# Max passes of a graph kernel: two steps per load request for two of the streams

## The diff under test

One request now loads two steps. Each of the two streams has two buffers of two steps (1 MB each) in place of three of one. The source one-hots of steps k+2 and k+3 are asked for at even k, at the same condition as step k+2's were; the destination rows of steps k+3 and k+4 at odd k, at the same condition as step k+3's were. A pass begins with two requests of 1 MB for destination rows in place of three of 512 KB, and the first source request behind them is of 1 MB too.

```diff
-            index_rows = [sb(f"dst_rows{i}", [P, CHUNK], I16, own) for i in range(3)]
-            source = [sb(f"source{i}", [P, CHUNK], BF16, own) for i in range(3)]
+            index_rows = [sb(f"dst_rows{i}", [P, 2, CHUNK], I16, own) for i in range(2)]
+            source = [sb(f"source{i}", [P, 2, CHUNK], BF16, own) for i in range(2)]
...
-            def load_index(sp, k, index_in):
-                sp.dma_start(index_rows[k % 3][:, :], step_row(step_dst_dram, k % STEPS1)).then_inc(index_in[k % 3], 16)
-
-            def index_loads(k):
-                return len([j for j in range(AHEAD, k + 1) if j % 3 == k % 3])
-
-            def load_source(sp, k, source_in):
-                sp.dma_start(source[k % 3][:, :], source_dram[k]).then_inc(source_in[k % 3], 16)
+            PAIRS1 = STEPS1 // 2
+
+            def load_index(sp, j, index_in):
+                of_pair = step_dst_dram[j % PAIRS1 * 2:j % PAIRS1 * 2 + 2].rearrange("k q s -> (k q s)")
+                sp.dma_start(index_rows[j % 2][:, :, :].rearrange("p k s -> p (k s)"), of_pair.partition_broadcast(P)).then_inc(index_in[j % 2], 16)
+
+            def index_loads(j):
+                return len([i for i in range(1, j + 1) if i % 2 == j % 2])
+
+            def load_source(sp, j, source_in):
+                sp.dma_start(source[j % 2][:, :, :], source_dram[2 * j:2 * j + 2].rearrange("k p s -> p k s")).then_inc(source_in[j % 2], 16)
...
-                nc.vector.tensor_scalar(hot[k % 2][b][:, :], index_rows[k % 3][:, :], node_f[:, b:b + 1], None, ALU.is_equal).then_inc(hot_ready, 1)
+                nc.vector.tensor_scalar(hot[k % 2][b][:, :], index_rows[k // 2 % 2][:, k % 2, :], node_f[:, b:b + 1], None, ALU.is_equal).then_inc(hot_ready, 1)
...
                     @block.sync
...
-                        for k in range(AHEAD, AHEAD + 3):
-                            load_index(sp, k, index_in)
+                        for j in (1, 2):
+                            load_index(sp, j, index_in)
                         for k in range(STEPS1 + 2):
-                            if k + 2 < STEPS1:
-                                if k:
+                            j, late = divmod(k, 2)
+                            if not late and j + 1 < PAIRS1:
+                                if j:
                                     sp.wait_ge(tile_done, k * QUADS)
-                                load_source(sp, k + 2, source_in)
-                            if AHEAD + 3 <= k + 3 < STEPS1 + AHEAD:
+                                load_source(sp, j + 1, source_in)
+                            if late and j + 2 <= PAIRS1 and j >= 1:
                                 sp.wait_ge(hot_ready, (k - AHEAD + 1) * DST_BLOCKS)
-                                load_index(sp, k + 3, index_in)
+                                load_index(sp, j + 2, index_in)
...
                         sp.wait_ge(complete, BUCKETS)
+                        load_source(sp, 0, source_in)
                         for k in range(AHEAD):
-                            load_source(sp, k, source_in)
                             load_factor(sp, k, factor_in)
```

More of the change, by code:

```diff
@@ L1289, in program, with source_loads @@
             AHEAD = 2
-            def load_index(sp, k, index_in):
-                sp.dma_start(index_rows[k % 3][:, :], step_row(step_dst_dram, k % STEPS1)).then_inc(index_in[k % 3], 16)
-            def index_loads(k):
-                return len([j for j in range(AHEAD, k + 1) if j % 3 == k % 3])
-            def load_source(sp, k, source_in):
-                sp.dma_start(source[k % 3][:, :], source_dram[k]).then_inc(source_in[k % 3], 16)
+            PAIRS1 = STEPS1 // 2
[6 more added lines that the diff above has]
+                sp.dma_start(source[j % 2][:, :, :], source_dram[2 * j:2 * j + 2].rearrange("k p s -> p k s")).then_inc(source_in[j % 2], 16)
+            def source_loads(j):
+                return len([i for i in range(1, j + 1) if i % 2 == j % 2])
             def load_factor(sp, k, factor_in):
@@ L1303, in make_hot @@
             def make_hot(k, b, hot_ready):
-                nc.vector.tensor_scalar(hot[k % 2][b][:, :], index_rows[k % 3][:, :], node_f[:, b:b + 1], None, ALU.is_equal).then_inc(hot_ready, 1)
+                nc.vector.tensor_scalar(hot[k % 2][b][:, :], index_rows[k // 2 % 2][:, k % 2, :], node_f[:, b:b + 1], None, ALU.is_equal).then_inc(hot_ready, 1)
             def loads_before(k):
                 return k // 3 + (0 if k % 3 < AHEAD else 1)
-            with phase("index_in0", "index_in1", "index_in2", "source_in0", "source_in1", "factor_in0", "factor_in1", "hot_ready",
+            with phase("index_in0", "index_in1", "source_in0", "source_in1", "factor_in0", "factor_in1", "hot_ready",
                        "lane_ready", "vec") as (
-                    block, index_in0, index_in1, index_in2, source_in0, source_in1, factor_in0, factor_in1, hot_ready, lane_ready, vec):
-                index_in = (index_in0, index_in1, index_in2)
+                    block, index_in0, index_in1, source_in0, source_in1, factor_in0, factor_in1, hot_ready, lane_ready, vec):
+                index_in = (index_in0, index_in1)
                 @block.gpsimd
@@ L1320, in _ @@
                 def _(sp):
+                    load_index(sp, PAIRS1, index_in)
+                    load_source(sp, 0, (source_in0, source_in1))
                     for k in range(AHEAD):
-                        load_index(sp, STEPS1 + k, index_in)
-                    for k in range(AHEAD):
-                        load_source(sp, k, (source_in0, source_in1))
                         load_factor(sp, k, (factor_in0, factor_in1))
-                    for sem in (source_in0, source_in1, factor_in0, factor_in1):
+                    for sem in (source_in0, factor_in0, factor_in1):
                         sp.wait_ge(sem, 16)
@@ L1334, in _ @@
                         link(nc.vector.tensor_scalar(pick[:, q, :], pick[:, 0, :], float(q * D + D - 1), None, ALU.is_equal))
+                    dve.wait_ge(index_in[PAIRS1 % 2], 16)
                     for k in range(STEPS1, STEPS1 + AHEAD):
-                        dve.wait_ge(index_in[k % 3], 16)
                         for b in range(DST_BLOCKS):
@@ L1340, in program @@
             with nc.Fori(0, 10):
-                with phase("vec", "index_in0", "index_in1", "index_in2", "source_in0", "source_in1", "source_in2", "factor_in0", "factor_in1", "factor_in2",
+                with phase("vec", "index_in0", "index_in1", "source_in0", "source_in1", "factor_in0", "factor_in1", "factor_in2",
                            "hot_ready", "tile_done", "tile_moved", "sum_done", "risen_ready", "best_ready", "turned_ready",
                            "stored0", "stored1", "stored2", "landed", "complete", "picked", "ends_in0", "ends_in1", "ends_in2", "ends_in3", "ends_in4") as (
-                        block, vec, index_in0, index_in1, index_in2, source_in0, source_in1, source_in2, factor_in0, factor_in1, factor_in2,
+                        block, vec, index_in0, index_in1, source_in0, source_in1, factor_in0, factor_in1, factor_in2,
                         hot_ready, tile_done, tile_moved, sum_done, risen_ready, best_ready, turned_ready,
                         stored0, stored1, stored2, landed, complete, picked, ends_in0, ends_in1, ends_in2, ends_in3, ends_in4):
-                    index_in, source_in = (index_in0, index_in1, index_in2), (source_in0, source_in1, source_in2)
+                    index_in, source_in = (index_in0, index_in1), (source_in0, source_in1)
                     factor_in, stored = (factor_in0, factor_in1, factor_in2), (stored0, stored1, stored2)
@@ L1377, in _ @@
                         sp.wait_ge(complete, BUCKETS)
+                        load_source(sp, 0, source_in)
                         for k in range(AHEAD):
-                            load_source(sp, k, source_in)
                             load_factor(sp, k, factor_in)
+                        sp.wait_ge(source_in[0], 16 * len(range(0, PAIRS1, 2)))
                         for i in range(AHEAD):
-                            sp.wait_ge(source_in[i], 16 * len(range(i, STEPS1, 3)))
                             sp.wait_ge(factor_in[i], 16 * len(range(i, STEPS1, 3)))
@@ L1436, in gather @@
                             if not q and k >= AHEAD:
-                                pe.wait_ge(source_in[k % 3], 16 * loads_before(k))
+                                pe.wait_ge(source_in[k // 2 % 2], 16 * source_loads(k // 2))
                             for j in range(SUBS):
                                 at = q * TILE + j * P
-                                last = nc.tensor.matmul(acc[n % 3][:, TILE + j * P:TILE + (j + 1) * P], blocks[DST_BLOCKS + j], source[k % 3][:, at:at + P],
+                                last = nc.tensor.matmul(acc[n % 3][:, TILE + j * P:TILE + (j + 1) * P], blocks[DST_BLOCKS + j], source[k // 2 % 2][:, k % 2, at:at + P],
```

(2 more changed lines are left out.)

## The program it belongs to

```python
def _L1_gnn_ref(signal, weights, edge_src, edge_dst, itr):
    n = signal.shape[0]
    sqrt_w = jnp.sqrt(weights)[:, None]

    def step(f, _):
        up = jnp.maximum(f[edge_dst] - f[edge_src], 0.0) * sqrt_w
        inf_norm = jax.ops.segment_max(up, edge_src, num_segments=n)
        inf_norm = jnp.maximum(inf_norm, 0.0)
        return (f + inf_norm, None)
    out, _ = jax.lax.scan(step, signal, None, length=itr)
    return out
...
x = _layernorm(x + _L0_gnn_ref(x, src, dst), axis=-1)
x = _layernorm(x + _L1_gnn_ref(x, edge_weight, src, dst, 10), axis=-1)
x = _layernorm(x + _L2_gnn_ref(x, edge_index, edge_weight, ...), axis=-1)
x = _layernorm(x + _L3_gnn_ref(x, edge_index, edge_attr_4, ...), axis=-1)
```

## Where the time went without the edit

| | us |
|---|---|
| time, median of 3 | 8545.18 |
| profiled execution, span | 9645.6 |
| VectorE busy in it | 6440.4 (67%) |
| TensorE busy (matmuls) | 6273.8 (65%) |
| ScalarE busy | 3431.2 (36%) |
| DMA, mean rate over the span | 152 GB/s |

### Its profile

How to read it: one execution, slowest core, us unless ns; L and a number is a source line. 1 busy time by engine, 2 the same in 40 slices (tenths; PEclk the granted TensorE clock), 3 DMA queues, 4 the chain that set the end, 5 groups by cost and what they waited for, 6 DMA issues and landing times. The chain is left out here.

```text
span 9645.6 us, 139593 instructions
## 1 busy us (share of the span) xinstructions
PE 6273.8 (65%) x41922; PEld 3098.2 (32%) x41922; DVE 6440.4 (67%) x10345; ACT 3431.2 (36%) x4321; POOL 3064.4 (32%) x2943
## 2 busy tenths in 40 slices
PE   3100120028797879788797988797788989365565
PEld 2100120013343434343343434343344545222222
DVE  8864560017687778787787888787888989433333
ACT  0000000002255545455455555554544444132233
POOL 0047527740032323232332323233300000555553
PEclk9999985559998989898998999898999999677777
DMA  2000001028676667666676766676676767101100
GB/s 83 3 13 1 5 22 25 11 83 294 222 233 205 217 199 231 196 216 212 196 230 204 230 212 224 201 231 202 202 270 231 292 233 292 33 21 22 22 22 24
DMA packets 527099, 1462.21 MB, mean 152 GB/s; under 512 B 118865, under 2 KB 154361, under 8 KB 496390
## 3 DMA queue, kind: packets, MB, share of 16 engines
q1 hardware_dynamic: 275360, 1119.95, 34.4%
q10 hardware_dynamic: 157440, 298.89, 8.8%
q0 software_dynamic: 93568, 33.84, 2.8%
HBM read 1160.35 MB, written 292.22 MB: 151 GB/s over the span
## 5 line engine op out<-in xcount | busy, mean ns | idle before, releaser
L1429 PE MATMUL acc<-dst_hot,parts 128*128 128x512 bf16 x11600 | 3023.5, 388 | 605.8 <-issue 408.5
L1488 ACT ACTIVATE parts_out<-acc 96x1024 bf16<-96x1024 f32 x2320 | 2342.9, 1020 | 2033.1 <-PE acc L1440 1743.4
L1392 POOL DMA_INDIRECT group_best<-best_dram,best_row x1250 | 1363.5, 1091 | 3024.5 <-SPq L1356 2711.2
L1304 DVE TENSOR_SCALAR dst_hot<-dst_rows,node_f 128x2048 bf16<-128x2048 int16 x2910 | 2052.6, 740 | 257.9 <-PE acc L1440 190.5
L1429 PEld LDWEIGHTS acc<-dst_hot,parts 128*128 x11600 | 1056.0, 98 | 1892.8 <-issue 816.9
L914 POOL DMA_INDIRECT gathered<-table_dram,source_index x719 | 730.3, 1016 | 1795.7 <-POOLq L158 1294.9
L309 POOL DMA_INDIRECT got<-edges_dram,record_index x928 | 940.5, 1013 | 860.1 <-DVEq L777 548.9
L1440 PE MATMUL acc<-source,parts 128*128 128x128 bf16 x9280 | 924.3, 223 | 6.7 <-issue 4.0
L1440 PEld LDWEIGHTS acc<-source,parts 128*128 x9280 | 642.9, 99 | 637.5 <-issue 366.0
L1511 DVE SCALAR_TENSOR_TENSOR risen<-rise,factor 128x512 f32<-128x512 f32 x580 | 401.0, 691 | 511.7 <-PE rise L1452 268.5
L1517 DVE TENSOR_TENSOR_SCAN best<-joined,best,risen 128x512 f32<-128x512 uint8 x570 | 728.6, 1278 | 0.7
(11 more groups left out here) (376 smaller groups left out, 7986.3 us busy)
## 6 DMA issues: line engine op xcount, KB each, us to landing
dst_rows<-step_dst_dram SPq DMA_DIRECT2D x582, 512.0 KB, 4.7
source<-source_dram SPq DMA_DIRECT2D x582, 512.0 KB, 8.0
dst_kept_in<-dst_hot_dram SPq DMA_DIRECT2D x174, 1280.0 KB, 5.7
best_dram<-best_out ACTq DMA_DIRECT2D x580, 256.0 KB
factor<-step_weight_dram ACTq DMA_DIRECT2D x560, 256.0 KB
sources<-source_dram SPq DMA_DIRECT2D x174, 512.0 KB, 6.6
dst_hot_dram<-dst_kept SPq DMA_DIRECT2D x58, 1280.0 KB
src_rows<-step_src_dram SPq DMA_DIRECT2D x58, 512.0 KB
```

The lines of the kernel that those rows point to most:

```text
L1304: nc.vector.tensor_scalar(hot[k % 2][b][:, :], index_rows[k % 3][:, :], node_f[:, b:b + 1], None, ALU.is_equal).then_inc(hot_ready, 1)
L1392: pool.indirect_dma_start(group_best[:, g, h, :], None, best_dram, bass.IndirectOffsetOnAxis(ap=best_row[:, i:i + 1], axis=0)).then_inc(en ...
L1429: nc.tensor.matmul(acc[n % 3][:, 0:TILE], blocks[b], hot[k % 2][b][:, q * TILE:(q + 1) * TILE], start=(b == 0), stop=(b == DST_BLOCKS - 1))
L1488: act.activation(moved[n % (2 * QUADS)][:, :], acc[n % 3][0:SPLIT, :], ACT.Copy).then_inc(tile_moved, 1)
```

## Expected

The prediction took TensorE and VectorE, waiting for each other, to bound the passes, with loads off the path. 8545 us plus zero for steady steps plus 5 us for pass starts gave 8550 us, range 8505 to 8605.

## Measured

Change in run time: -0.34%.

| | before | after |
|---|---|---|
| time, median | 8545.18 us | 8506.75 us |
| range of five runs | 8525.2 to 8548.21 | 8501.54 to 8523.35 |
| ratio | | 0.9966, 95% interval 0.9955 to 0.9977 |

The kernel is 0.34% faster, 29 us of 8545 by the ratio (8545.18 x 0.0034); the two medians lie 38 us apart. The forecast was 5 us slower; the median lies just inside the range, the direction is the other one.

A forecast was written before the change was run, and what follows sets the result against it.

The forecast's parts named there:

- the sum: Whole kernel: 8545 us, zero for the steady steps, plus 5 us for the passes' starts, gives 8550 us.
- one for the pass's start (5 us more): Pass's start: third 1 MB request lands near 3046, needed near 3048; 20 us in ten passes at risk, 5 counted.
- neither engine waits for a load worth naming: In the passes: TensorE and VectorE wait for each other, 43.5 and 25.3 us, with no load wait worth a row.
- The sum of a steady step is zero: Steady steps: bytes and both engines' operations stay the same and loads run ahead of need, so no time changes.
- A load of 1 MB was to take 8 to 10 us: Steady steps: estimated landing time of each paired load, from 8.0 us for 1 MB of both streams before.
- The 12 us: Steady steps: time allowed for a load, requested two steps of 5.98 us ahead of its first use.
- The danger named as the strongest: Steady steps: no spare buffer, one step in five loses 0.7 us, about 80 us, 8625 us; slower by over 0.3%: 0.28.

The follow-up runs named there:

- The first trace: The kernel before, unchanged, profiled the first time: that execution took 9645.6 us where the timed runs take 8545.
- the second: The kernel before, unchanged, traced a second time: 8524.5 us; all later comparisons use this trace.

## Looking back

### Why the prediction was wrong

**The main cause.** The kernel became 29 us faster by the ratio of 0.9966 (medians 8545.18 and 8506.75 us), and some 20 of them lie at the ends of the ten passes: from a pass's last transposition to the sum of its maxima into the rows it took 28.1 us before and 26.1 after. That stretch waits for GpSimd's last gathers, which go out one after the other, 1.4 us apart. Two side effects of the pairs shorten it. First, at the pass's end the source one-hots for the next pass are asked for ahead of the factors and no longer mixed with them: from the last gather to VectorE's last maximum it took 6.4 us before and 5.6 after, and in ten traces of variants this time went by the order alone (5.5 to 5.9 us with the source one-hots first, 6.4 to 6.7 mixed). Second, a pass's last loads go out earlier, away from the last stores, for which the gathers wait: the last gather went out 20.6 us behind the last transposition before and 19.5 after. The kernel before with this order, without its last request for destination rows and with no load paired had an end of 26.3 us and took 8514.36 us, ratio 0.9977, 19 us less. It also left out 512 KB of loads a pass, and its steps were 0.7 us shorter than before in the trace, so some of its 19 us may come from that. It needn't be that request: with the source one-hots in pairs alone, where it stays and the last source request goes out earlier instead, the end was 26.1 us too, at 8501.51 us (ratio 0.9964).

**The step that failed: the sum left out the pass's end.** It had a term for the steady steps (zero) and one for the pass's start (5 us more), and none for the stretch in which the previous pass ends, although the diff changes the requests there. That there was something to gain could be seen in the trace of before: VectorE waited 83.7 us for the last gathers in its ten passes.

**That neither engine waits for a load worth naming was false.** It was read from a pass of an execution that took 9645.6 us where the timed runs take 8545, and its waits are not those of a usual execution; even so it shows 18.2 us of waits for destination rows over the whole of it. In an execution of 8524.5 us VectorE waited 164.3 us for destination rows and 80.9 us for factors. The first trace had given a hint: besides being 13% too long, it put 211.9 us of waits of VectorE's weighing step down to "remote", that is to no load or engine of this core, where the second names the factor load.

**"The sum of a steady step is zero" nearly held, for another reason.** The steps of a pass took 362.7 us before and 361.8 after, a difference within one execution's scatter. Not because the loads are off the path: the waits for them add up to 250 us before (164 for rows, 81 for factors, 5 for one-hots) and to 250 after (4, 21 and 226). They moved from VectorE to TensorE. With half of the source one-hots' bytes left out, they all but vanished and a pass's steps took 348.2 us, the whole kernel 8376.86 us (ratio 0.9820). Later waits for the stores, so that loads go out some 4 us earlier, only moved them to the factors, 294 us in the kernel before, at 8537.01 us (ratio 1.0008, interval 0.9996 to 1.0019).

The Trainium skill, in "DMA: Bandwidth & Descriptors", section "Issuing engines are not separate DMA queues", says that transfers started by different engines end up on the same 16 DMA engines and interleave. The traces agree: when the loads on SyncE's queue went out some 4 us earlier, VectorE's waits for the factor load, which ScalarE's queue asks for, grew from 81 to 294 us, and in the kernel after, with source pairs some 5 us earlier, from 21 to 401. The Trainium skill, in "DMA: Bandwidth & Descriptors", section "Bandwidth", has the rule "Batch DMAs to ≥1 MiB for ≥75% of peak". By it the larger requests would be the gain; here they were not, since with two requests of 512 KB for each pair the kernel had ratio 0.9955, no worse than 0.9966, and the stretch from 2400 to 2600 us moved 249 GB/s before and 251 after.

**The landing time came out by luck, the time allowed for it was wrong.** A load of 1 MB was to take 8 to 10 us of the 12 that two steps give. The 8 us were the landing time that the first profile has for source one-hots, but that is of two loads (6.3 and 9.7 us) asked for before the passes, and none of a pass is in it. In the passes, as worked out from the trace's semaphore counts, 512 KB of source one-hots took 7.2 us before and a source pair 9.2 after, inside the estimate. The 12 us were too much: a request doesn't go out when its condition is met, as SyncE's queue also waits for the stores, 3268.8 us in all in the passes, and so a pair goes out 9.4 us before its first use. 9.2 of 9.4 leaves nothing, and TensorE waited for source one-hots 239 times, 0.9 us each.

**The danger named as the strongest did occur.** The forecast's slower case had a step in five losing 0.7 us by loads without a spare buffer. After the change four of ten steps (239 of 580) have such a wait, of 0.9 us. What makes them late is the wait for stores ahead of them in the queue: with that wait one step later and the same two buffers they were gone, though the factors' waits then cost more. The waits didn't cost as much as forecast, since the waits for rows and factors went at the same time. By the traces it costs the change part of its worth: destination rows in pairs alone had steps of 358.5 us and a ratio of 0.9948, both streams in pairs 361.8 us and 0.9966. The intervals of these two ratios overlap (0.9932 to 0.9964 and 0.9955 to 0.9977), so that the half change is the better one is likely and not shown.

**The pass's start has the right size by luck.** 5 us in ten passes were put in for a third request of 1 MB that might land too late for TensorE's third step. The stretch from a pass's end to the next first transposition did grow from 25.1 to 25.5 us, 4 us in ten. But TensorE's weight loads sat idle for only 0.3 us before the source one-hots of the third step, after as before, so that load wasn't late. The delay is there already at the second step, whose source one-hots come into use 20.0 us after the last pass's end and not 19.5; the three kernels with the destination rows in pairs of 1 MB all have 25.5 us. Why is not shown.

**What stays open.** Why the steps gain 4.2 us a pass with paired rows alone isn't settled: the wait for rows is no smaller there (203 us), only that for factors is gone. The two parts of the end, 0.8 us by the order and 1.1 by the earlier last gather, come from the traces; the time did not resolve the order alone (ratio 0.9995, interval 0.9986 to 1.0004). What holds the loads and stores together at some 250 GB/s isn't shown. Nor is it why the factors' 256 KB take longer to land than 512 KB of one-hots: a factor load's semaphore gets five counts in the trace where a source load's gets sixteen, so the two are split differently, and no run changed that.

### What to carry to other kernels

When bytes set a stage's waits, moving or merging requests mostly moves the waits (250 us before the change and 250 after); look at all streams together, the small one on another queue first, and cut bytes. Price the pass's end as its own stage: what goes out beside the last stores and gathers delays them, and ten passes multiply it. Before using a landing time from the profile, look how many loads it covers and where they lie. And before summing from a trace, hold its span against the timed runs: one that is 13% longer can hide the very waits that decide.

### What the runs showed of the hardware

- A load asked for earlier made the kernel slower. With the wait for stores one step later the kernel after took 8637.85 us (ratio 1.0132): its source pairs went out 14.6 us before use in place of 9.4, their wait of 226 us went to 0, and the wait for the 256 KB factor loads on the other queue went from 21 to 401 us.
- 248 to 251 GB/s at a DMA busy share of 0.75 to 0.77 was all that the full stretches of the kernels before and after moved, while engines waited for loads; with a sixth fewer bytes asked for in a step they moved 213 to 221 GB/s at 0.65 to 0.70, and but for 3 us at the start nobody waited for a load.
- Larger pieces cost the DMA engines nearly the same time for the same bytes: 275360 packets took 38.6% of 8524.5 us, 228800 packets 38.5% of 8500.7 us.
- The smaller load took longer to land. In the passes of the kernel before, 256 KB of factors on ScalarE's queue landed 12.3 us after the request in the median, 512 KB of source one-hots on SyncE's queue after 7.2 us.
- GpSimd's gathers went out 1.4 us apart, so each one left over when the last store has landed lengthens a pass's end by about that.
